# One gathered table looked up by fp32 products in the first group, and SBUF laid out anew

## What was changed

Table 23 becomes the last of the gathered tables. In group 0 alone it is not gathered (15 gathers per tile in place of 16): it is loaded whole, 1250 rows as 125 partitions of 8 rows and 125 of 2 rows, behind the loads of five one-hot tables. TensorE spreads its ids into a bank, VectorE makes ten one-hot rows of 256 for it in two instructions, TensorE runs ten fp32 matmuls behind the products of the fifth table, and ScalarE copies the result to its place. Its ids travel with those of the one-hot tables. Its buffers lie over ones used later (`x1_high` and `x1_low`, `gram`). SBUF is allocated in another order: small tensors first, padded by `rest`, then the operands of TensorE, each at a multiple of 1024 bytes; before, small tensors stood ahead of `x1`, the weights and the one-hot buffers. `h2_part` goes: the scaled half of `h2` is written in place.

```diff
@@ -26,16 +26,24 @@
 ONEHOTS = [N_ONEHOT] * GROUPS
 SMALL = min(TABLE_ROWS)
 ONEHOT_TABLES = [f for f in range(N_TABLES) if TABLE_ROWS[f] == SMALL][:N_ONEHOT]
-TABLE_ORDER = [f for f in range(N_TABLES) if f not in ONEHOT_TABLES] + ONEHOT_TABLES
+
+
+FIRST_TABLE = 23
+FIRST_ROWS = 2
+TABLE_ORDER = [f for f in range(N_TABLES) if f not in ONEHOT_TABLES + [FIRST_TABLE]] + [FIRST_TABLE] + ONEHOT_TABLES
 N_RESIDENT = min(ONEHOTS)
 GATHERED_TABLES = TABLE_ORDER[:N_TABLES - N_RESIDENT]
 N_GATHERED = len(GATHERED_TABLES)
+
+GATHERED = [N_GATHERED - (1 if q == 0 else 0) for q in range(GROUPS)]
 SPLIT = 1 + N_TABLES - N_ONEHOT
 OH_ROWS = 8
 OH_PARTS = SMALL // OH_ROWS
 ONEHOT_BUFS = 3
 
 AHEAD = 2
+
+FIRST_AFTER = 5
 SHARED = ONEHOT_BUFS - 1
 
 LATE_TABLES = 2
@@ -44,7 +52,7 @@
 
 
 PER_BANK = 512 // TILE
-BATCHES = [[min(PER_BANK, N_TABLES - x - i) for i in range(0, N_TABLES - x, PER_BANK)] for x in ONEHOTS]
+BATCHES = [[min(PER_BANK, n - i) for i in range(0, n, PER_BANK)] for n in GATHERED]
 BATCH_SIZES = [size for q in range(GROUPS) for b in range(SLOTS) for size in BATCHES[q]]
 EMB_SLOTS = 6
 
@@ -178,36 +186,18 @@
 
             return ctx2.enter_context(nc.sbuf_tensor(name, shape, fp32))
 
-        ids_all = sb("ids_all", [128, N_TILES, N_GATHERED], i32)
-        ids_by_table = sb("ids_by_table", [128, N_ONEHOT, GCOLS], i32)
-        emb = sb("emb", [128, EMB_SLOTS, PER_BANK, DIM])
-        featT = sb("featT", [128, SLOTS * GMM * HALVES, FEATURES, PER_HALF])
-        gram = sb("gram", [GRAM_ROWS, SLOTS, PER_HALF, PAIR_G, GMM])
-        with ExitStack() as ctx2:
-            last_gram = under("last_gram", [PAIR_G, PAIR_G, TILE])
-        table_high = sb("table_high", [OH_PARTS, N_ONEHOT, OH_ROWS * DIM], fp32r)
-        table_raw, table_low = over("table", [OH_PARTS, N_ONEHOT, OH_ROWS * DIM])
+
+        ident = sb("ident", [128, 128])
         row_id_int = sb("row_id_int", [128, OH_ROWS], i32)
         row_id = sb("row_id", [128, OH_ROWS])
-        ident_r = sb("ident_r", [N_ONEHOT, N_ONEHOT], fp32r)
-        x1 = sb("x1", [128, KT1, GCOLS])
-
-        with nc.sbuf_tensor("ids_cast", [N_ONEHOT, GCOLS], fp32r) as ids_cast:
-            pass
-        x1_high = sb("x1_high", [128, KT1, GCOLS], fp32r)
-        x1_low = sb("x1_low", [128, KT1, GCOLS], fp32r)
-        h2 = sb("h2", [128, M2, GCOLS])
-        h2_part = sb("h2_part", [128, GCOLS])
-        h2_sum = sb("h2_sum", [128, GCOLS])
+        first_id_int = sb("first_id_int", [128, FIRST_ROWS], i32)
+        first_id = sb("first_id", [128, FIRST_ROWS])
+        ident_r = sb("ident_r", [N_ONEHOT + 1, N_ONEHOT + 1], fp32r)
         ones = sb("ones", [128, 1])
-        y = sb("y", [128, N_TILES])
-        w1_high = sb("w1_high", [128, KT1, HIDDEN1], fp32r)
-        w1_raw, w1_low = over("w1", [128, KT1, HIDDEN1])
-        w2_high = sb("w2_high", [128, M1, HIDDEN2], fp32r)
-        w2_raw, w2_low = over("w2", [128, M1, HIDDEN2])
         w3_sb = sb("w3_sb", [128, M2])
         b2_sb = sb("b2_sb", [128, M2])
-        ident = sb("ident", [128, 128])
+        y = sb("y", [128, N_TILES])
+        sb("rest", [128, 8])
 
         onehot_own = sb("onehot_own", [128, SHARED, OH_ROWS, GCOLS], fp32r)
         with ExitStack() as ctx3:
@@ -215,6 +205,36 @@
             h1_low = ctx3.enter_context(nc.sbuf_tensor("h1_low", [128, M1, GCOLS], fp32r))
         onehot_shared = sb("onehot_shared", [128, OH_ROWS, GCOLS], fp32r)
         onehots = [onehot_own[:, k, :, :] for k in range(SHARED)] + [onehot_shared[:, :, :]]
+        with ExitStack() as ctx2:
+            last_gram = under("last_gram", [PAIR_G, PAIR_G, TILE])
+        table_high = sb("table_high", [OH_PARTS, N_ONEHOT, OH_ROWS * DIM], fp32r)
+        table_raw, table_low = over("table", [OH_PARTS, N_ONEHOT, OH_ROWS * DIM])
+        w1_high = sb("w1_high", [128, KT1, HIDDEN1], fp32r)
+        w1_raw, w1_low = over("w1", [128, KT1, HIDDEN1])
+        w2_high = sb("w2_high", [128, M1, HIDDEN2], fp32r)
+        w2_raw, w2_low = over("w2", [128, M1, HIDDEN2])
+        x1 = sb("x1", [128, KT1, GCOLS])
+
+        with nc.sbuf_tensor("first_onehot", [128, OH_ROWS, GCOLS], fp32) as first_onehot:
+            pass
+        x1_high = sb("x1_high", [128, KT1, GCOLS], fp32r)
+        x1_low = sb("x1_low", [128, KT1, GCOLS], fp32r)
+
+        with nc.sbuf_tensor("ids_cast", [N_ONEHOT + 1, GCOLS], fp32r) as ids_cast:
+            pass
+        h2 = sb("h2", [128, M2, GCOLS])
+        h2_sum = sb("h2_sum", [128, GCOLS])
+        featT = sb("featT", [128, SLOTS * GMM * HALVES, FEATURES, PER_HALF])
+        emb = sb("emb", [128, EMB_SLOTS, PER_BANK, DIM])
+
+        with ExitStack() as ctx1:
+            def first(name, shape):
+                return ctx1.enter_context(nc.sbuf_tensor(name, shape, fp32))
+            first_raw = first("first_raw", [OH_PARTS, (OH_ROWS + FIRST_ROWS) * DIM])
+            first_onehot_end = first("first_onehot_end", [128, FIRST_ROWS, GCOLS])
+        gram = sb("gram", [GRAM_ROWS, SLOTS, PER_HALF, PAIR_G, GMM])
+        ids_by_table = sb("ids_by_table", [128, N_ONEHOT, GCOLS], i32)
+        ids_all = sb("ids_all", [128, N_TILES, N_GATHERED], i32)
 
         ps_t = [pb(f"ps_t{i}", [128, PER_BANK * TILE]) for i in range(2)]
         ps_p = [pb(f"ps_p{i}", [128, PER_PAIR * GCOLS]) for i in range(2)]
@@ -362,6 +387,10 @@
             return (ps_m[1][:, :].rearrange("p (k n) -> p k n", k=last - first), raw[:, k, :], high[:, k, :],
                     low[:, k, :])
 
+
+        first_parts = [(slice(0, OH_ROWS * DIM), slice(0, SMALL), OH_ROWS),
+                       (slice(OH_ROWS * DIM, (OH_ROWS + FIRST_ROWS) * DIM), slice(SMALL, TABLE_ROWS[FIRST_TABLE]), FIRST_ROWS)]
+
         def group_ids(q, first, last):
 
             src = ids_t[q:q + 1, first * GCOLS:last * GCOLS].to_broadcast([128, (last - first) * GCOLS])
@@ -379,6 +408,11 @@
 
             sp.dma_start(ids_all[:, :, :].rearrange("p t f -> p (t f)"), ids_v).then_inc(ids_loaded, 16)
             for i in range(N_ONEHOT):
+                if i == FIRST_AFTER:
+                    for part, rows, unit in first_parts:
+                        src = tables[FIRST_TABLE][rows, :].rearrange("(p k) d -> p (k d)", k=unit)
+                        for p in (slice(0, LOAD_PARTS), slice(LOAD_PARTS, OH_PARTS)):
+                            sp.dma_start(first_raw[p, part], src[p, :]).then_inc(first_table_loaded, 16)
                 table = table_of(0, i)
                 src = tables[ONEHOT_TABLES[table]].rearrange("(p k) d -> p (k d)", k=OH_ROWS)
                 for p in (slice(0, LOAD_PARTS), slice(LOAD_PARTS, OH_PARTS)):
@@ -454,6 +488,8 @@
             pool.affine_select(out=ident[:, :], in_=ident[:, :], compare_op=ALU.not_equal, fill=1.0,
                                base=0, pattern=[[-1, 128]], channel_multiplier=1).then_inc(ident_ready, 1)
             pool.iota(row_id_int[:, :], pattern=[[1, OH_ROWS]], base=0, channel_multiplier=OH_ROWS)\
+                .then_inc(row_ids_made, 1)
+            pool.iota(first_id_int[:, :], pattern=[[1, FIRST_ROWS]], base=SMALL, channel_multiplier=FIRST_ROWS)\
                 .then_inc(row_ids_made, 1)
 
             pool.wait_ge(ids_loaded, 16)
@@ -487,8 +523,23 @@
             def spread_ids(i):
 
                 table = table_of(0, i)
-                nc.tensor.matmul(ps_m[i % 2][:, 0:GCOLS], ident_r[:, table:table + 1].to_broadcast([N_ONEHOT, 128]),
+                nc.tensor.matmul(ps_m[i % 2][:, 0:GCOLS], ident_r[:, table:table + 1].to_broadcast([N_ONEHOT + 1, 128]),
                                  ids_cast[:, :], start=True, stop=True).then_inc(ids_spread, 1)
+
+            def spread_first_ids():
+                nc.tensor.matmul(ps_t[0][:, 0:GCOLS], ident_r[:, N_ONEHOT:].to_broadcast([N_ONEHOT + 1, 128]),
+                                 ids_cast[:, :], start=True, stop=True).then_inc(first_ids_spread, 1)
+
+            def first_table_product():
+
+                pe.wait_ge(first_table_loaded, 64)
+                pe.wait_ge(first_onehot_made, 2)
+                n = OH_ROWS + FIRST_ROWS
+                for k in range(n):
+                    rows = first_onehot[0:OH_PARTS, k, :] if k < OH_ROWS else first_onehot_end[0:OH_PARTS, k - OH_ROWS, :]
+                    last = nc.tensor.matmul(ps_t[1][:, 0:GCOLS], first_raw[:, k * DIM:(k + 1) * DIM], rows,
+                                            start=(k == 0), stop=(k == n - 1))
+                last.then_inc(first_used, 1)
 
             def onehot_product(q, i):
                 table = table_of(q, i)
@@ -527,6 +578,12 @@
                 n = batch_at(q, b, i)
                 slot, count = batch_slot(n)
                 pe.wait_ge(gathered[slot], 16 * count)
+                if n == 0:
+
+                    pe.wait_ge(first_onehot_made, 2)
+                if n == 1:
+
+                    pe.wait_ge(first_copied, 1)
                 if n >= 2:
                     pe.wait_ge(bank_copied[n % 2], bank_uses(n % 2, n))
                 for k in range(BATCH_SIZES[n]):
```

(44 more changed lines are left out.)

## The computation

```python
combined = concat([dense_features[:, None, :], stack([tbl_f[ids[:, f]] for f in range(26)], axis=1)], axis=1)
z = einsum('bfd,bgd->bfg', combined, combined)[:, iu, ju]     # 27 x 27, upper triangle: 351 products
h = maximum(concat([z, dense_features]) @ W_top1 + b_top1, 0) # 479 x 512
h = maximum(h @ W_top2 + b_top2, 0)                           # 512 x 256
y = h @ W_top3                                                # 256 x 1
```

## Where the time went without the edit

| | |
|---|---|
| time, median of 3 runs | 353.52 us (352.24 to 354.02) |
| the profiled execution's own time | 352.23 us |
| its span | 350.4 us |
| PE, PEld busy | 324.2 us (93%), 311.2 us (89%) |
| DVE, ACT, POOL busy | 246.7 us (70%), 140.1 us (40%), 247.6 us (71%) |
| mean granted TensorE clock | 0.99 of full speed |
| DMA | 42.78 MB, mean 122 GB/s |
| chain that ended last | PE 44%, POOL 31% (all of it the gathers, L469), issue 13%, DMA 9% |

### Profiler output for the unedited kernel

The page is one execution under the profiler, slowest core; times in us unless marked ns, Lnnn a source line. Parts: engine busy times, 40 slices in busy tenths (PEclk is TensorE's granted clock), DMA queues, the critical chain, the costliest instruction groups (busy, mean ns, idle before and its releaser), DMA issues.

```text
span 350.4 us, 9992 instructions
## 1 busy us (share of the span) xinstructions
PE 324.2 (93%) x4346; PEld 311.2 (89%) x4346; DVE 246.7 (70%) x214; ACT 140.1 (40%) x278; POOL 247.6 (71%) x269
## 2 busy tenths in 40 slices
PE   6968899998999989998999989998999989999577
PEld 5857898988999989988999989998999989999576
DVE  7799979973798557973499547984499636943432
ACT  2578765462423332352414423243413424243312
POOL 5777777777777777777777777777777777777220
PEclk9999999999999999999999999999999999999699
DMA  5999555544446435444355444364354444324110
GB/s 180 239 257 305 201 95 110 141 161 93 90 107 199 101 77 103 134 159 94 72 118 163 135 88 95 98 204 94 71 109 128 164 91 103 97 54 94 34 24 2
DMA packets 59906, 42.78 MB, mean 122 GB/s; under 512 B 47437, under 2 KB 52168, under 8 KB 59863
## 3 DMA queue, kind: packets, MB, share of 16 engines
q1 hardware_dynamic: 50514, 24.99, 27.4%
q0 software_dynamic: 8560, 16.97, 19.9%
q10 hardware_dynamic: 789, 0.18, 0.3%
HBM read 36.72 MB, written 5.20 MB: 120 GB/s over the span
## 4 chain that ended last, share of the span: by engine, by line
PE 44%; POOL 31%; issue 13%; DMA 9%; SPq 2%; ACT 1%; DVE 1%; ACTq 0%; DVEq 0%; POOLq 0%
POOL emb L469 31%; PE ps_p L517 26%; PE gram_banks L559 7%; DMA emb<-in_tbl_dram,ids_all 4%; PE ps_t L533 3%; DMA table_raw<-in_tbl_dram 3%; SPq L385 2%; PE ps_m L592 2%; PE ps_m L590 2%; PE ps_m L591 2%; DMA x<-last_gram 1%; PE gram_banks L570 1%; DVE last_gram L776 1%; ACT featT L935 0%; PE ps_m L490 0%
## 5 line engine op out<-in xcount | busy, mean ns | idle before, releaser
L469 POOL DMA_INDIRECT emb<-in_tbl_dram,ids_all x256 | 243.0, 949 | 79.5 <-issue 73.8
L760 DVE TENSOR_TENSOR onehot_own<-ids_by_table,ps_m 128x2048 fp32r<-128x2048 int32 x49 | 110.3, 2281 | 19.3 <-PE ps_p L517 17.0
L517 PE MATMUL ps_p<-onehot_own,table_high 125*128 125x256 f32 x432 | 105.9, 287 | 4.0 <-issue 1.7
L517 PE MATMUL ps_p<-onehot_own,table_low 125*128 125x256 f32 x432 | 102.9, 279 | 0.0
L517 PEld LDWEIGHTS ps_p<-onehot_own,table_high 125*128 125x128 f32 x432 | 81.2, 188 | 5.6 <-issue 2.3
L517 PEld LDWEIGHTS ps_p<-onehot_own,table_low 125*128 125x128 f32 x432 | 81.3, 188 | 0.0
L935 ACT ACTIVATE featT<-ps_p 128x512 f32<-128x512 f32 x40 | 26.3, 659 | 76.1 <-PE ps_p L517 76.1
L760 DVE TENSOR_TENSOR onehot_shared<-ids_by_table,ps_m 128x2048 fp32r<-128x2048 int32 x21 | 47.9, 2281 | 10.9 <-ACT h L1027 10.9
L559 PEld LDWEIGHTS gram_banks<-featT 128*52 128x52 f32 x1920 | 48.8, 128 | 4.3 <-issue 3.2
L559 PE MATMUL gram_banks<-featT 128*52 128x52 f32 x1920 | 50.6, 213 | 1.5 <-ACT featT L935 0.8
L517 PE MATMUL ps_p<-onehot_shared,table_high 125*128 125x256 f32 x192 | 47.0, 285 | 1.9 <-issue 1.8
(11 more groups left out here) (86 smaller groups left out, 373.6 us busy)
## 6 DMA issues: line engine op xcount, KB each, us to landing
ids_by_table<-in_ids_t_dram SPq DMA_DIRECT2D x7, 896.0 KB
gram_dram<-gram SPq DMA_DIRECT2D x60, 84.5 KB
table_raw<-in_tbl_dram SPq DMA_DIRECT2D x10, 448.0 KB
emb<-in_tbl_dram,ids_all POOLq DMA_INDIRECT x256
ids_by_table<-in_ids_t_dram SPq DMA_DIRECT2D x7, 384.0 KB, 3.8
w_raw<-in_W_top_dram SPq DMA_DIRECT2D x1, 1024.0 KB, 22.8
x<-in_dense_t_dram SPq DMA_DIRECT2D x7, 128.0 KB
x<-gram_dram SPq DMA_DIRECT2D x7, 78.0 KB
```

Source lines behind the costliest of these rows:

```text
L469: pool.indirect_dma_start(out=emb[:, slot, k, :], out_offset=None, in_=tables[GATHERED_TABLES[f]][:, :], in_offset=bass.IndirectOffsetOnAx ...
L517: last = nc.tensor.matmul(onehot_rows(q, i, 1), part[:, table, dims], rows[:, k, :], start=(k == 0 and part is table_high), stop=(k == OH_ ...
L760: nc.vector.tensor_tensor(onehots[onehot_place(q, i)], ids_at.unsqueeze(1).to_broadcast(shape), rows_at.unsqueeze(2).to_broadcast(shape), ...
```

## On the chip

Change in run time: +0.49%.

The changed kernel takes 354.25 us, median of 20 runs (352.93 to 355.20); the kernel before 352.19 us, median of 20 runs (350.98 to 354.41), of which the three behind the 353.52 us of the table above are the first. The ratio is 1.0049, with a 95% interval of 1.0035 to 1.0063: slower by about half a per cent, where 350.9 us had been forecast. The forecast was a gain of 2.6 us on 353.5 us; measured is a loss of 2.06 us on 352.19 us. The profiled execution of the changed kernel took 354.84 us, its span is 352.9 us (before: 352.23 us and 350.4 us).

The account below looks back on a forecast made before the run. The prediction took GpSimd's gathers to bound the kernel behind the start. Two fewer gathers gave 353.5 - 2.5 = 351.0 us, perhaps a few tenths less in the tail: 350.9 us, range 348.8 to 353.6.

Parts of the forecast that it names:

- For the new addresses I count nothing: All of TensorE's operands: no cost counted for their new places in SBUF, since no profile row shows one.
- a gain alone from a new layout: If the new addresses helped, only the last 25 us would show it; perhaps a few tenths less in the tail.
- Since the gathers bound the rest: Behind the start GpSimd's gathers, one every 1.25 us, set the pace; faster TensorE products would show only in the tail.
- The two gathers are worth 2.5 us: Group 0: two gathers fewer move every later gather forward by 2 x 1.25 = 2.5 us.
- The ten fp32 products at about 3.0 us: TensorE, group 0: 16 products took 4.73 us, so ten cost about 3.0 us, partly hidden in gaps.
- The sum of the delay, 2 to 4 us: End of group 0: TensorE was expected to be 2 to 4 us late.
- GpSimd stalls only if the first batch's buffer is late ... 2.5 us are spare.: Group 0: first transposes ended at 29.6 us, the seventh batch would start at 32.1 us, leaving 2.5 us spare.
- TensorE regains its delay ahead of the last gather: About 1 us of wait per group, some 7 us in all, covers the 2.5 + 2 to 4 us needed.
- The way to slower that I named: Group 0: VectorE and TensorE work adds up, buffers come late, GpSimd stalls, 3.4 us lost: 356.9 us; slower had chance 0.08.
- the 1.1 us forecast: VectorE, group 0: ten more one-hot rows cost 2.9 us against 1.78 us idle, so it slips about 1.1 us.
- The base of the sum: Whole kernel: the time before the change, 353.5 us, from which the 2.5 us gain was subtracted.

## Afterwards

### Why the prediction was wrong

**The main cause.** The changed kernel takes 354.25 us where 352.19 were taken before, because the new addresses make TensorE's products slower by about 2.5 ns each, and with this pace a subtraction of VectorE with two sources in SBUF lies, in six groups of seven (one of seven before), on the start of a gather, which then lasts up to 1.51 us in place of 0.94. The end hangs on the last gather, and gathers lasted 2.4 us longer in all; this and a stall of 1.6 us in the first group are more than the 2.5 us that the two dropped gathers gave, and the last gather starts 1.45 us later. Three runs that each take one link away fall to the same time: the old place of the one-hot buffers against the tables gives 351.83 us, all the old addresses 351.81 us, and the new addresses with the subtraction's second source in PSUM (its result is then not the low part) 351.94 us. That the gathers are what the slow products cost is shown by the last of these, where the products stay slow. That it took six groups and not two is in part chance: with eight of the ten fp32 products left out, and the same slow products, only two gathers were held.

**"For the new addresses I count nothing: no row shows that an operand's place costs TensorE time."** This is the step that failed. The profile after has the same 432 products of `onehot_own` and `table_low` at 105.1 us and not 102.9, and the new addresses alone, with table 23 gathered as before, took 353.50 us (ratio 1.0028, 1.0009 to 1.0046), 1.4 us more than the kernel before beside it. That the rows before showed no such cost was no evidence: they had one set of addresses only. In the kernel before, the one-hot buffers lay 800 bytes behind the tables modulo 1024; after the change both lay at 0. The prediction allowed for a gain alone from a new layout.

**"Since the gathers bound the rest"** was right before the change, and led to the wrong conclusion that nothing else could move the time there. TensorE's own pace went from some 38.9 us a group (the 40.03 us from 165.63 to 205.66 less a wait of 1.12) to 39.26, still under the 40.0 us of 32 gathers. But the gathers' pace itself isn't a constant of 1.25 us: it depends on which instruction of VectorE a gather meets. The prediction put this at nothing. The Trainium skill says the same: in "SBUF — State Buffer", section "A bandwidth-pool intuition that's wrong (but worth ruling out)", a GpSimd DMA that meets a VectorE instruction holding the port they share is blocked until about 115 ns behind that one's end, and in "GPSIMD Engine Reference", section "8. Key points", the instructions that contend are those in a 2-port mode "or with two SBUF inputs". The traces agree in the main: the gather at 199.09 us began 0.69 us before the subtraction's end and lasted 0.57 us longer than usual, so it was held nearly as long as the rest of the subtraction (0.12 us less, and not 115 ns more: here the measurement decides); and with one source in PSUM the gather at 120.64, inside an instruction of the same 0.96 us, lasted 0.94 us.

**The two gathers are worth 2.5 us.** This held. With the old addresses and the table's products the last gather started at 321.2 us against 323.1, which is 2.5 less a stall of 1.5, with 0.7 us less in long gathers.

**The ten fp32 products at about 3.0 us** was a size that was off: they took 4.75 us. The row of the trace counted 16 for 4.73 us; an fp32 product leaves two rows, so these were the eight products of one table and not sixteen. Taken so, that row would give 5.9 us for ten; its first rows start 0.43 us apart and those from 9.4 us on 0.22. The next table's eight are the better measure, and give 3.72 x 10/8 = 4.65 us:

```profile
12.18 3.72 PE L513 MATMUL ps_p<-onehot_own,table_raw 125*128 125x256 f32 x16
```

The sum of the delay, 2 to 4 us, still reached the measured 4.0 us at its upper end.

**"GpSimd stalls only if the first batch's buffer is late ... 2.5 us are spare."** The condition was right and met: the first transposes ended at 33.6 us where 32.1 us was the limit that I had worked out, and GpSimd stalled 1.6 us. I had named the condition and the delay of up to 4 us side by side, and not put them together. With two of the ten products the first transposes came at 29.44 us, the stall was gone and the time was 352.87 us, 1.4 us less than the changed kernel (table 23's lookup was incomplete there, and four fewer gathers were held, so not all of the 1.4 us is the stall's).

**TensorE regains its delay ahead of the last gather.** It did, though late: waits for gathers return in groups 5 to 7 (0.9, 0.8 and 0.9 us). At 0.74 us a group (40.0 less 39.26) in place of 1.1, it just sufficed, and the held gathers, which put the gathers off, helped. With one source in PSUM, and so none held by the subtraction, TensorE waited for a gather only once more, 0.5 us.

**The way to slower that I named** (2.9 + 3.0 us of added work in group 0, 3.4 us lost) had the stall in it, of which 1.6 us came. VectorE slipped by 1.0 us, about the 1.1 us forecast: its first compare behind the new ones started at 13.29 us against 12.29. The kernel did become slower, but mostly by another way: this one has no held gather in it.

**The base of the sum.** It started from 353.5 us, the median of three runs; with 20 runs the kernel before has 352.19 us. The forecast was thus 1.3 us too high from its start, and measured by the change (2.6 us forecast as gain, 2.06 us found as loss) the miss is 4.7 us and not 3.4.

**What stays open.** Without the address cost the change should still win 2.5 - 1.6 = 0.9 us, a ratio of 0.9974. The three repaired kernels have 0.9981 (0.9960 to 1.0003), 0.9987 (0.9968 to 1.0007) and 0.9998 (0.9986 to 1.0009): the first two intervals hold this gain as well as none, the third doesn't. The profiled executions have 28.2 to 28.4 us behind the last gather in these three, and 27.3 in the kernel before. The hole in the last pairwise products was 1.05 us before and 1.25 to 1.97 us in them (1.74 in the kernel with the new addresses alone), and TensorE waited 2.2 to 2.6 us for the last group's layer inputs, 1.0 before. With one profile of each I can't say whether that is the change or chance.

The clock may have a part in it. In none of the 65 executions of kernels with table 23's products in the first group was the mean granted clock above 0.995; of 82 executions without them (58 of them of the kernel before), 37 had 0.998 or more. In the kernel with the new addresses and one source in PSUM an execution at 0.99 took 353.4 us and one at 1.00 took 351.3. In the profiles the stretches at 0.5 of the clock, that is at 1.2 GHz, lie behind the last gather in all kernels, and in one kernel also in the first group. No run tells what the products have to do with it.

Nor does any run vary the distance between two operands alone. By the order of allocation, with each tensor rounded up to 32 bytes, four distances between the tensors' starts modulo 1024 can be read off: 0 was slow (119.6 to 119.8 ns from one product to the next at full clock), and 96 (`x1` and the first layer's weights before, 118.5 ns), 576 (h1 and the second's, 116.5 ns) and 800 (one-hot buffers and tables, 116.5 ns) were faster. The stationary slices are 512 bytes apart, so a product's own two operands lie at these distances or 512 bytes from them.

### What to carry to other kernels

Aligning the operands of a matmul to a round number can make it slower: look at where the moving and the stationary operand lie to each other, and when SBUF is laid out anew, measure the layout in a run of its own, before anything else rides on it. When GpSimd issues gathers and bounds the kernel, list the instructions of VectorE with two sources in SBUF, and give one of the sources a place in PSUM (tried here only with an instruction that writes something else) or keep them off; a shift of half a microsecond anywhere in a loop can set such an instruction on a gather in every pass. A lookup moved from a gather to products pays only if the buffers that the gathers wait for still come free in time, so the spare time of the first buffer is to be compared with the delay, and not only the sums of work.

### What was unexpected of the hardware

- A 256-column fp32r product takes about 119.1 ns (half of the pair's 238.2) where its two tensors start 800 bytes apart modulo 1024, and 121.6 ns where they start at the same address modulo 1024, with a mean granted clock of 0.99 in both executions. From the start of one to the next inside a table, at full clock, it is 116.5 and 119.6 ns. Moving both to 192 modulo 1024 left the first layer's products slow (119.7 ns from one to the next, 118.5 before the change).
- A gather that starts while VectorE runs an instruction with two SBUF sources is held nearly to its end: 0.37 us longer for 0.50 us of overlap (120.76 us), 0.57 longer for 0.69 (199.09), 0.72 longer for 0.85 (77.23 us in the kernel before), each time the overlap less about 0.13 us. An overlap of 0.05 us cost nothing (198.02 us in the kernel before). One that started with the subtraction, 0.01 us behind its start, was not held; the subtraction took 1.00 us and not 0.96 (316.87 us in the kernel before).
- The collision seems to keep itself going: 30 gathers at 1.25 us and one held, 1.25 + 0.55 us, make 39.3 us, which is TensorE's pace of 39.26 us a group, and the meetings are 31 gathers apart (62nd, 93rd, 124th, 155th, 186th), only the last one 32 (218th). No run tests this.
- A fp32 product of 256 columns leaves two rows in the trace and takes about 0.475 us (ten in 4.75 us), four times an fp32r product.
